# Selective-scan layer of a four-layer kernel: partitions of the scan hold (state row, sequence) instead of channels, and ScalarE carries the state from segment to segment

## The chip, the cores and the metric

One core of one Trainium2 chip. The metric is device time in microseconds of one execution of the whole program, the median of several runs. The program has one launch and runs four layers in a row, each of them starting after the one before it has stored its rows.

## The reference, cut to what matters

The four layers are a chunked state-space layer, a local attention layer, a selective-scan layer and a layer of routed experts. Only the third is touched. It works on B = 8 sequences of L = 1024 tokens with 128 model channels, 256 inner channels and 16 states for each channel:

```
xn = x * rsqrt(mean(x * x) + 1e-06) * norm_w
x_branch, gate = split(xn @ W_in.T)
xc = silu(causal_conv_4_taps(x_branch) + conv_b)
dt = soft_clamp(softplus(xc @ W_dt.T + b_dt), 0.001, 0.1, 0.5)
Bp, Cp = xc @ W_B.T, xc @ W_C.T
dA = exp(soft_clamp(dt[..., None] * A, -8.0, 8.0, 0.5))   # soft_clamp is a scaled tanh
dB = dt[..., None] * Bp[:, :, None, :]
def step(h, inp):                                         # h is (8, 256, 16)
    dA_t, dB_t, x_t, C_t, t = inp
    h = h * dA_t + dB_t * x_t[:, :, None]
    nrm = jnp.sqrt(jnp.sum(h * h, axis=(1, 2), keepdims=True))
    fac = jnp.minimum(20.0 / (nrm + 1e-08), 1.0)
    h = jnp.where(t % 10 == 0, h * fac, h)
    y = jnp.einsum('bdn,bn->bd', h, C_t) + D_param * x_t
    return (h, y)
out = x + 0.5 * sigmoid(residual_scale) * ((y * silu(gate)) @ W_out.T)
```

Every tenth step scales the whole state of a sequence by a factor that needs the norm over all its 256 x 16 values, so a stretch of ten steps (a segment) can't begin before the one ahead of it has ended and its norm is known.

## The kernel before

`scan_layer` has three parts. `scan_layer_rows` (engine blocks named c0) normalises the rows, stores them and leaves their transpose in SBUF as `xnT`. `scan_layer_blocks` (c1) does everything up to the product with W_out. `scan_layer_end` (c2) adds the residual.

c1 pads the time axis to 1040 steps, cuts it into segments of SEG = 10 steps and takes two segments as a block (BLK = 20): 52 blocks, 104 segments. The partitions are 128 channels, and there are K = 2 halves of them. The free axis of `decay` and `state` holds 256 rows (half, sequence, state), each with 11 columns: the state carried in, and ten steps. One scan instruction of VectorE (L1928) over 2816 elements computes a segment.

All engines have their own program, written out by hand as a function `step(blk, j)` that the loop `turns` calls for every block. Each engine runs its list strictly in order, and waits on semaphores that the others count up (`mark` adds one, `need` and `before` wait). Around one segment they do this:

- VectorE: the scan; the square and the sum of the last column (L1931, L1932); a copy of the norms (L1922); the products that feed the next segment (`inputs`, L1916, two of 1280 elements); then `carry`: three small operations that turn the norm into the factor (L1937 to L1939) and one that writes the scaled column into the next segment (L1942). Once in a block it also makes the softplus argument (L1893), dt * x (L1902) and the gate product (L1954).
- GpSimd: the power 0.5 of the norm (L1655), then the product of state and C in place (L1659, two of 1280 elements).
- TensorE: the norm as a product with ones (L1795); the sum over the 16 states as 16 products with the identity for each half (L1808) and D * x (L1809); and for later blocks the projections with the convolution folded into four taps (L1766), gate (L1769), dt (L1783), B and C (L1787) and the output projection (L1833).
- ScalarE, for each block: Silu of the projections (L1685, L1687), exponential and logarithm of the softplus (L1725, L1726), the clamp of dt (L1695, L1699), 32 tanhs of 160 elements straight into `decay` (L1707), two exponentials of 2560 elements in place (L1713), and the copies of B and C and of the output rows (L1721, L1722, L1734). The functions lie in different tables, and a change of table is an `ACT_TABLE_LOAD`.
- SyncE: B and C of a block go to DRAM (`spread`) and come back to all 128 partitions in one transfer (`rep`).

## Time and profile before

| | us |
|---|---|
| median of 3 runs | 5749.88 (5749.13 to 5767.27) |
| span of the profiled execution | 5737.1 |
| VectorE busy | 4150.7 (72%) |
| TensorE busy | 4240.0 (74%) |
| ScalarE busy | 2807.1 (49%) |
| GpSimd busy | 2173.8 (38%) |

The span runs from the first to the last instruction of the profiled execution. That execution was not timed as a run of its own; the median of the runs is 12.8 us above its span. The busy shares are means over four layers with different limits, so they say little about the third. That layer's c1 part lies between 3347.8 us and 5252.1 us of the span, 1904.3 us or a third of it.

### The profile page before, as it was taken

Reading aid. Unit: us, or ns where it says so; the run is one execution under the profiler, and the core shown is the slowest. Engines: PE = TensorE matmul, PEld = TensorE weight load, DVE = VectorE, ACT = ScalarE, POOL = GpSimd, SP = SyncE. Lnnn points to the kernel's source line nnn. Section 1 sums busy time; section 2 is a strip of 40 time slices with the busy share of each in tenths; the row PEclk is TensorE's granted clock in tenths of the full one; section 3 lists DMA queues with packets and bytes.
Section 4 is the critical chain, followed back from the end, with each engine's and each line's share of the span. In section 5 each row is a group of like instructions: output and inputs, shape, how many; then the busy total and the mean of one; then the engine's idle time right before and its main releaser. Section 6 shows DMA issues by size and latency. Waiting matters only on the chain. (4 is left out here: it accounts for less than half of the span.)

```text
span 5737.1 us, 83736 instructions
## 1 busy us (share of the span) xinstructions
PE 4240.0 (74%) x27706; PEld 3360.8 (59%) x27706; DVE 4150.7 (72%) x7570; ACT 2807.1 (49%) x5996; POOL 2173.8 (38%) x1370
## 2 busy tenths in 40 slices
PE   7888847777777777787777437777777777774587
PEld 4554535555555665565555337776777777774355
DVE  4555466666565666667666559999999999995688
ACT  4444434444444444454444255666666666660122
POOL 2433443333333333333333124444444444442233
PEclk9898878899899998899988767788888787885788
DMA  0000010000000000000000122222222222222200
GB/s 21 7 15 15 4 47 3 10 3 11 3 11 3 4 9 3 10 3 10 3 6 3 39 90 77 76 76 76 76 76 76 76 78 75 76 95 73 69 22 22
DMA packets 170114, 207.98 MB, mean 36 GB/s; under 512 B 50783, under 2 KB 161738, under 8 KB 163083
## 3 DMA queue, kind: packets, MB, share of 16 engines
q1 hardware_dynamic: 169867, 204.61, 10.9%
q8 instruction: 164, 2.69, 0.2%
q14 instruction: 83, 0.68, 0.0%
HBM read 174.10 MB, written 26.30 MB: 35 GB/s over the span
## 5 line engine op out<-in xcount | busy, mean ns | idle before, releaser
L1808 PE MATMUL c_bank<-c_state,c_ident 128*128 128x80 f32 x6528 | 834.3, 290 | 0.0
L1808 PEld LDWEIGHTS c_bank<-c_state,c_ident 128*128 128x128 f32 x6528 | 817.1, 207 | 18.6 <-issue 18.6
L1928 DVE TENSOR_TENSOR_SCAN c_state<-c_decay,c_state 128x2816 f32<-128x2816 f32 x104 | 626.6, 6025 | 21.6 <-ACT c_decay L1713 5.9
L1659 POOL TENSOR_TENSOR c_state<-c_state,c_rep 128x1280 f32<-128x1280 f32 x208 | 625.1, 3025 | 6.8 <-DVE c_state L1928 6.8
L1655 POOL TENSOR_TENSOR c_norm<-c_ssum,c_half_pow 128x8 f32<-128x8 f32 x103 | 238.7, 2317 | 1018.5 <-DVE c_ssum L1922 1018.5
L1707 ACT ACTIVATE c_decay<-c_dt,c_a_scale 128x160 f32<-128x160 f32 x1664 | 538.2, 421 | 5.2
L976 PE MATMUL b_bank<-b_w_qkv,b_hT 128*128 x768 | 438.6, 721 | 38.4 <-issue 24.6
L837 POOL TENSOR_TENSOR b_rstd<-b_var,b_minus_half 128x4 f32<-128x4 f32 x32 | 32.2, 1006 | 1070.1 <-DVE b_var L1136 1070.1
L911 ACT ACTIVATE b_probs<-b_shifted_s 128x512 f32<-128x512 f32 x256 | 161.3, 630 | 548.4 <-DVE b_shifted_s L1226 548.4
L1916 DVE TENSOR_TENSOR c_state<-c_rep,c_dtx 128x1280 f32<-128x1280 f32 x208 | 410.6, 2016 | 10.4 <-DVE c_dtx L1902 7.9
L966 PE MATMUL b_bank<-b_ident,b_rot 128*128 128x128 f32 x1024 | 167.0, 316 | 285.5 <-DVE b_rot L1200 285.5
L832 POOL TENSOR_TENSOR b_inv<-b_ss,b_minus_half 128x16 f32<-128x16 f32 x128 | 371.0, 2898 | 0.0
L1225 DVE TENSOR_REDUCE b_row_max<-b_bank 128x4 f32<-128x512 f32 x256 | 177.1, 692 | 251.5 <-PE b_bank L1000 179.9
L966 PEld LDWEIGHTS b_bank<-b_ident,b_rot 128*128 128x128 f32 x1024 | 133.7, 162 | 370.6 <-issue 352.5
L1795 PE MATMUL c_bank<-c_ssq,c_ones 128*128 128x8 f32 x206 | 52.4, 327 | 370.5 <-DVE c_ssq L1932 370.3
L976 PEld LDWEIGHTS b_bank<-b_w_qkv,b_hT 128*128 128x128 f32 x768 | 171.6, 237 | 239.3 <-issue 239.3
L825 POOL TENSOR_TENSOR b_rot_cos<-b_shifted_s,b_tab_now 128x512 f32<-128x512 f32 x128 | 178.3, 1393 | 342.6 <-ACT b_shifted_s L884 342.6
L1200 DVE TENSOR_TENSOR b_rot<-b_rot_sin,b_inv 128x1024 f32<-128x1024 f32 x128 | 267.6, 2090 | 50.0 <-issue 24.7
L1795 PEld LDWEIGHTS c_bank<-c_ssq,c_ones 128*128 128x128 f32 x206 | 43.7, 264 | 385.1 <-DVE c_ssq L1932 385.1
L1207 DVE TENSOR_REDUCE b_ss<-b_square 128x16 f32<-128x1024 f32 x128 | 156.2, 1220 | 133.0 <-ACT b_square L883 124.5
L1937 DVE TENSOR_SCALAR c_fac<-c_norm 128x8 f32<-128x8 f32 x103 | 239.0, 2321 | 10.0 <-POOL c_norm L1655 10.0
L1766 PE MATMUL c_bank<-c_xnT,c_w_conv 128*128 (+1 forms) x832 | 235.3, 471 | 14.4 <-DVE c_state L1882 14.4
(336 smaller groups left out, 10983.2 us busy)
## 6 DMA issues: line engine op xcount, KB each, us to landing
c_rep<-scan_spread SPq DMA_DIRECT2D x52, 2560.0 KB, 8.8
c_xt<-after_attention SPq DMA_DIRECT2D x16, 512.0 KB, 4.1
scan_out<-c_rows SPq DMA_DIRECT2D x104, 40.0 KB
a_xt<-in_x SPq DMA_DIRECT2D x8, 512.0 KB, 4.8
after_mamba<-a_yo SPq DMA_DIRECT2D x8, 512.0 KB, 3.5
b_xt<-after_mamba SPq DMA_DIRECT2D x8, 512.0 KB, 5.4
after_attention<-b_last_rows SPq DMA_DIRECT2D x8, 512.0 KB, 3.5
scan_rows<-c_xn SPq DMA_DIRECT2D x8, 512.0 KB, 3.9
```

Source lines behind the costliest of these rows:

```text
L832: inv_ready.mark(pool.tensor_tensor(inv[:, c % 2].rearrange("p a h -> p (a h)"), ss[:, c % 2].rearrange("p a h -> p (a h)"), minus_half[:] ...
L966: ins = pe.transpose(bank[6 + a][:, j * P:(j + 1) * P], rot[:, c % 2, a, 2 * j:2 * j + 2].rearrange("p h e -> p (h e)"), ident[:])
L976: ins = pe.matmul(bank[3 * (c % 2) + j][:], hT[:, c * P:(c + 1) * P], w_qkv[:, bass.ds(depth, 1), j].squeeze(1), start=True, stop=True)
L1200: rot_ready.mark(dve.tensor_tensor(rot[:, c % 2].rearrange("p a h e -> p (a h) e"), rot_sin[:, c % 2].rearrange("p a h e -> p (a h) e"), w ...
L1655: norm_ready.mark(pool.tensor_tensor(norm[:], ssum[:], half_pow[:], ALU.pow))
L1659: ins = pool.tensor_tensor(h, h, rep[:, k, 1, :, seg], ALU.mult)
L1707: ins = act.activation(d6[:, :, q, :, n, 1:1 + SEG], dt[:, q].rearrange("p b (s t) -> p s b t", s=2), ACT.Tanh, scale=a_scale[:, q, n:n + 1])
L1766: pe.matmul(bank[0][:, q * B * (1 + BLK):(q + 1) * B * (1 + BLK)], w_conv[:, j, q], xnT[:, :, bass.ds(blk * BLK + j, 1 + BLK)], start=(j = ...
L1808: pe.matmul(to, ident[:], s6[:, q, n, :, 0:SEG], start=(n == 0), stop=False)
L1916: ins = dve.tensor_tensor(to, rep[:, k, 0, :, seg], wide(dtx[:, k, q, :, seg * SEG:(seg + 1) * SEG], 2, [P, B, NS, SEG]), ALU.mult)
L1928: scan_ready.mark(dve.tensor_tensor_scan(h, decay[:, k, seg].rearrange("p r t -> p (r t)"), h, 0.0, ALU.mult, ALU.add))
L1937: own(dve.tensor_scalar(fac[:], norm[:], 1e-8, None, ALU.add))
```

## The change

Only c0 and c1 change; the other three layers and c2 do the same as before.

- The partitions of the scan are now the 16 states x 8 sequences = 128 rows (n, b), and the free axis holds the 256 channels with 11 columns each. A scan is still one instruction over 2816 elements, and there are still 104.
- A block has 40 steps, so four segments, and there are 26 blocks.
- ScalarE computes tanh(dt * A) as before with channels on partitions, now 32 tanhs of 320 elements for 40 steps, into `th`. TensorE transposes them (`decays_in`, 20 transposes for each segment, in five groups of four that alternate between two PSUM banks), and ScalarE takes each group from PSUM through the exponential into `decay` (`exps`, five of 512 elements).
- dt * x is computed by GpSimd, transposed by TensorE (`turn_dtx`), copied by ScalarE, and goes through DRAM so that each of the 128 partitions gets the 10 x 256 values of its sequence (`dtx_rep`, 1310 KB for each segment, in place of the 2560 KB for each block of 20 steps). B is one number for each partition and step and lies in PSUM (`b_of`).
- C is no longer multiplied in by GpSimd. It is spread into a small stationary matrix (`cpad`, `spots`), and ten products of TensorE, one for each step, with 32 (or 16) columns of weights and 256 moving columns of `state` read at a stride of 44 bytes, sum over the states (`outputs`). They go to three column groups of the array in turn. ScalarE copies the result (`rows_y`), TensorE turns it back to channels (`turn_y`), and the gate and W_out follow.
- The norm: ScalarE squares and sums the last column (`square`), TensorE adds over the rows of one sequence (`norms`, one column), VectorE takes the larger of it and 1 (`excess`), GpSimd raises it to -0.5 (`factor`, one element), and ScalarE writes the scaled column into the next segment (`carry`).
- c0 stores the transpose to DRAM instead of keeping it in SBUF, and c1 loads 40 steps and what the taps need at a time.

The core of the diff, where lines that return early at the ends of the sequence are left out:

```diff
-BLK = 2 * SEG
+BLK = 4 * SEG
...
+    PAIR = 2
+    NP = SEG // PAIR
+    PARTS = [(0, 4), (4, SEG)]
+    NU = len(PARTS)
...
+            def tanhs(blk, k, lo, hi):
+                for n in range(lo, hi):
+                    if n == 0:
+                        dt_ready.wait(act, blk, 1)
+                        t_tanh.wait(act, blk - 1, 0)
+                    q, m = divmod(n, NS)
+                    ins = act.activation(th[:, k, q, m], dt[:, k, q], ACT.Tanh, scale=a_scale[:, q, m:m + 1])
+                if hi == K * NS:
+                    th_ready.mark(ins)
...
+            def exps(blk, s):
+                scanned.wait(act, blk, s - 1)
+                for p in range(NP):
+                    t_tanh.wait(act, blk, s * NP + p + 1)
+                    exp_read.mark(act.activation(decay[:, s % 2, :, 1 + PAIR * p:1 + PAIR * (p + 1)].rearrange("p d t -> p t d"),
+                                                 tan_bank[(s + p) % 2][:].rearrange("p (t d) -> p t d", t=PAIR), ACT.Exp, scale=16.0))
...
+            def dtx_rows_in(blk, s):
+                t_dtx.wait(act, blk, s + 1)
+                if not isinstance(blk, int) or blk * SEGS + s >= 2:
+                    act.wait_ge(dtx_out[s % 2], blk * 32 + 16 * (s // 2))
+                dtxT_ready.mark(act.activation(dtxT[:, s % 2], dtxT_ps, ACT.Copy))
...
+            def square(blk, s):
+                scanned.wait(act, blk, s + 1)
+                sq_ready.mark(act.activation(squares[:], state[:, s % 2, :, SEG], ACT.Square, scale=1.0 / 20.0, accum_out=ssq[:, 0:1]))
...
+            def carry(blk, s):
+                fac_ready.wait(act, blk, s + 1)
+                mm_y.wait(act, blk, s)
+                carried.mark(act.activation(state[:, (s + 1) % 2, :, 0], state[:, s % 2, :, SEG], ACT.Identity, scale=fac[:, 0:1]))
...
+            def step(blk, j):
+                for s in range(SEGS):
+                    nxt, at = (s + 1) // SEGS, 8 * ((s + 1) % SEGS)
+                    def some(lo, hi):
+                        tanhs(blk + 1 + nxt, (j + 1 + nxt) % 2, at + lo, at + hi)
+                    exps(blk + nxt, (s + 1) % SEGS)
+                    if s == 2:
+                        softplus(blk + 2)
+                        for q in range(K):
+                            x_in(blk + 3, (j + 3) % RING, q)
+                        gate_in(blk + 3, (j + 3) % RING, 0)
+                        clamp_tanh(blk + 2, j % 2)
+                    some(0, 3)
+                    if s == 0:
+                        bc_in(blk + 2)
+                    dtx_rows_in(blk, s + 3)
+                    out(blk, s - 3)
+                    if s == 2:
+                        gate_in(blk + 3, (j + 3) % RING, 1)
+                    some(3, 6)
+                    rows_y(blk, s - 1)
+                    square(blk, s)
+                    some(6, 8)
+                    carry(blk, s)
...
+            def decays_in(blk, k, s):
+                th_ready.wait(pe, blk, 1)
+                for p in range(NP):
+                    exp_read.wait(pe, blk, s * NP + p - 1)
+                    to = tan_bank[(s + p) % 2][:].rearrange("p (t q d) -> p t q d", t=PAIR, q=K)
+                    for t in range(PAIR):
+                        for q in range(K):
+                            ins = pe.transpose(to[:, t, q], th[:, k, q, :, :, s * SEG + PAIR * p + t].rearrange("p n b -> p (n b)"), ident[:])
+                    t_tanh.mark(ins)
...
+            def outputs(blk, s):
+                scanned.wait(pe, blk, s + 1)
+                cpad_ready.wait(pe, blk, s + 1)
+                yrow_ready.wait(pe, blk, s)
+                for i in range(4):
+                    for g in range(3):
+                        t = 4 * g + i
+                        if t < SEG:
+                            m = 32 if g < 2 else 16
+                            ins = pe.matmul(y_dtx[32 * g:32 * g + m, 0:K * P], cpad[:, s % 2, t, 0:m], state[:, s % 2, :, t],
+                                            start=(i == 0), stop=(i == (3 if g < 2 else 1)))
+                mm_y.mark(ins)
...
+            def turn_y(blk, j, s):
+                yrow_ready.wait(pe, blk, s + 1)
+                yg_ready.wait(pe, blk, s)
+                rows_ready.wait(pe, blk, s - 1)
+                over_ready.wait(pe, blk, s + 2 if there(blk, s + 2) else NSEG - 1 - blk * SEGS)
+                for q in range(K):
+                    pe.matmul(yT_ps[:, q, 0:TOK], yrow[:, q * P:(q + 1) * P], ident[:, 0:TOK], start=True, stop=False)
+                    ins = pe.matmul(yT_ps[:, q, 0:TOK], d_diag[:, q], xc[:, j, q, :, s * SEG:(s + 1) * SEG].rearrange("p b t -> p t b"),
+                                    start=False, stop=True)
+                t_y.mark(ins)
...
+            def norms(blk, s):
+                sq_ready.wait(pe, blk, s + 1)
+                over_ready.wait(pe, blk, s)
+                rows_ready.wait(pe, blk, s - 2)
+                mm_norm.mark(pe.matmul(mix[:, 0:1], same_b[:], ssq[:], start=True, stop=True))
...
+            def step(blk, j):
+                for s in range(SEGS):
+                    nxt, prev = (s + 1) // SEGS, -1 if s == 0 else 0
+                    decays_in(blk + nxt, (j + nxt) % 2, (s + 1) % SEGS)
+                    if s == 0:
+                        for m in range(K):
+                            project_dt(blk + 2, (j + 2) % RING, m)
+                    elif s == 2:
+                        project_gate(blk + 3, (j + 3) % 2, 0)
+                    outputs(blk, s - 1)
+                    if s == 0:
+                        project_bc(blk + 2, (j + 2) % RING)
+                    turn_dtx(blk, s + 3)
+                    late = -1 if s < 2 else 0
+                    turn_y(blk + late, (j + late) % RING, (s - 2) % SEGS)
+                    project_out(blk, s - 3)
+                    if s == 1:
+                        for q in range(K):
+                            project_x(blk + 3, (j + 3) % 2, q)
+                    elif s == 2:
+                        project_gate(blk + 3, (j + 3) % 2, 1)
+                    norms(blk, s)
...
+            def inputs(blk, j, s, part):
+                if part == 0:
+                    if s == 0:
+                        take_b(blk, j)
+                    dve.wait_ge(dtx_in[s % 2], blk * 32 + 16 * (s // 2) + 16)
+                    mm_y.wait(dve, blk, s - 1)
+                lo, hi = PARTS[part]
+                at = j * BLK + s * SEG
+                u_ready.mark(dve.tensor_tensor(state[:, s % 2, :, 1 + lo:1 + hi].rearrange("p d t -> p t d"), dtx_rep[:, s % 2, lo:hi],
+                                               wide(b_of[:, at + lo:at + hi], 2, [P, hi - lo, K * P]), ALU.mult))
...
+            def scan(blk, s):
+                exp_read.wait(dve, blk, s * NP + NP)
+                u_ready.wait(dve, blk, s * NU + NU)
+                carried.wait(dve, blk, s)
+                h = state[:, s % 2].rearrange("p d t -> p (d t)")
+                scanned.mark(dve.tensor_tensor_scan(h, decay[:, s % 2].rearrange("p d t -> p (d t)"), h, 0.0, ALU.mult, ALU.add))
...
+            def excess(blk, s):
+                mm_norm.wait(dve, blk, s + 1)
+                over_ready.mark(dve.tensor_scalar(over[:], mix[:, 0:1], 1.0, None, ALU.max))
...
+            def factor(blk, s):
+                over_ready.wait(pool, blk, s + 1)
+                carried.wait(pool, blk, s)
+                fac_ready.mark(pool.tensor_tensor(fac[:], over[:], minus_half[:], ALU.pow))
```

How the order on two engines moves. ScalarE's list before, for one block of two segments (c_ marks the tiles of this layer):

```order
L1685 ACTIVATE c_xc<-c_bank,c_conv_b 128x168 x2
L1687 ACTIVATE c_sg<-c_bank 128x320
L1695 ACTIVATE c_soft<-c_soft,c_dt_shift 128x320
L1699 ACTIVATE c_dt<-c_soft,c_dt_mid 128x320
L1707 ACTIVATE c_decay<-c_dt,c_a_scale 128x2x8x10 x32
L1713 ACT_TABLE_LOAD
L1713 ACTIVATE c_decay<-c_decay 128x256x10 x2
L1721 ACTIVATE c_bc<-c_bank 16x160
L1722 ACTIVATE c_bc<-c_bank 16x160
L1725 ACTIVATE c_soft<-c_soft 128x320
L1726 ACT_TABLE_LOAD
L1726 ACTIVATE c_soft<-c_soft 128x320
```

After the change, ScalarE from the exponentials of the second segment of a block to its carry, a segment without work for later blocks:

```order
L1857 ACTIVATE c_decay<-c_tan 128x2x256 x5
L1847 ACTIVATE c_th<-c_dt,c_a_scale 128x320 x3
L1866 ACTIVATE c_dtxT<-c_y_dtx 80x256
L1874 ACTIVATE c_rows<-c_mix 80x128
L1847 ACTIVATE c_th<-c_dt,c_a_scale 128x320 x3
L1894 ACTIVATE c_yrow<-c_y_dtx 80x256
L1880 ACTIVATE c_squares,c_ssq<-c_state 128x256
L1847 ACTIVATE c_th<-c_dt,c_a_scale 128x320 x2
L1887 ACTIVATE c_state<-c_state,c_fac 128x256
```

The square and the carry, which were VectorE's, now stand at the end of every segment's list of ScalarE, and the tanhs are cut into pieces between them. In the third segment of each block this follows the exponentials:

```order
L1857 ACTIVATE c_decay<-c_tan 128x2x256 x5
L1826 ACTIVATE c_soft<-c_soft 128x640
L1828 ACT_TABLE_LOAD
L1828 ACTIVATE c_soft<-c_soft 128x640
L1804 ACT_TABLE_LOAD
L1804 ACTIVATE c_xc<-c_in,c_conv_b 128x328 x2
L1812 ACTIVATE c_sg<-c_in 128x320
L1834 ACTIVATE c_soft<-c_soft,c_dt_shift 128x640
L1837 ACTIVATE c_dt<-c_soft,c_dt_mid 128x640
L1847 ACTIVATE c_th<-c_dt,c_a_scale 128x320 x3
```

All of a block's gates, softplus and clamp stand there in one piece, ahead of that segment's square. TensorE's list before, for one block, from a norm to the next segment's outputs:

```order
L1795 MATMUL c_bank<-c_ssq,c_ones 128x8
L1783 MATMUL c_bank<-c_xc,c_w_dt 128x160 x4
L1787 MATMUL c_bank<-c_xc,c_w_bc 16x160 x4
L1808 MATMUL c_bank<-c_state,c_ident 128x80 x16
L1809 MATMUL c_bank<-c_xc,c_d_diag 128x80
L1808 MATMUL c_bank<-c_state,c_ident 128x80 x16
L1809 MATMUL c_bank<-c_xc,c_d_diag 128x80
L1795 MATMUL c_bank<-c_ssq,c_ones 128x8
```

And after the change, TensorE's list for the last segment of a block:

```order
L2007 MATMUL c_tan<-c_ident,c_th 128x128 x20
L2032 MATMUL c_y_dtx<-c_state,c_cpad 32x256 x2
L2032 MATMUL c_y_dtx<-c_state,c_cpad 16x256
L2032 MATMUL c_y_dtx<-c_state,c_cpad 32x256 x2
L2032 MATMUL c_y_dtx<-c_state,c_cpad 16x256
L2032 MATMUL c_y_dtx<-c_state,c_cpad 32x256 x4
L2017 MATMUL c_y_dtx<-c_ident,c_dtx 80x128 x2
L2045 MATMUL c_mix<-c_ident,c_yrow 128x80
L2046 MATMUL c_mix<-c_xc,c_d_diag 128x80
L2045 MATMUL c_mix<-c_ident,c_yrow 128x80
L2046 MATMUL c_mix<-c_xc,c_d_diag 128x80
L2056 MATMUL c_mix<-c_w_out,c_yg 80x128 x2
```

The norm (L2065) follows as the last row of the segment, where before it was the first: the transposes for the next segment and the outputs of the one before stand ahead of it.

## Rows read from the trace of the kernel before

**Rows 1.** Windows: us, busy us (count) of each engine, PEclk, DMA share, GB/s.
```profile
core 0: us, PE busy (x) PEld busy (x) DVE busy (x) ACT busy (x) POOL busy (x), PEclk, DMA share, GB/s
3347.80:3394.30 46.50, 19.61 (x92) 16.61 (x92) 8.17 (x22) 25.44 (x54) 0.10 (x1) 0.68 0.26 85
3394.30:5222.10 1827.80, 1383.64 (x9298) 1300.20 (x9298) 1692.42 (x1282) 1145.84 (x2393) 854.85 (x309) 0.81 0.21 76
5222.10:5252.10 30.00, 21.02 (x110) 19.95 (x109) 8.06 (x7) 0.76 (x2) 5.77 (x2) 0.67 0.02 5
```

**Rows 2.** Waits in that window: total us, times, longest.
```profile
POOL c_norm L1655 <- DVE c_ssum L1922: 1018.5, 103, 54.4
PE c_bank L1795 <- DVE c_ssq L1932: 370.3, 92, 16.3
```

**Rows 3.** Groups of VectorE in that window: busy us, mean ns | idle.
```profile
L1928 DVE TENSOR_TENSOR_SCAN c_state<-c_decay,c_state 128x2816 f32<-128x2816 f32 x104 | 626.6, 6025 | 21.6 <-ACT c_decay L1713 5.9 <-DVE c_state L1942 5.9
L1937 DVE TENSOR_SCALAR c_fac<-c_norm 128x8 f32<-128x8 f32 x103 | 239.0, 2321 | 10.0 <-POOL c_norm L1655 10.0
L1931 DVE TENSOR_TENSOR c_sq<-c_state 128x256 f32<-128x256 f32 x103 | 63.0, 612 | 3.5
L1902 DVE TENSOR_TENSOR c_dtx<-c_dt,c_xc 128x320 f32<-128x320 f32 x51 | 24.6, 482 | 0.0
```

**Rows 4.** Timeline of VectorE: start us, duration.
```profile
3360.34 0.27 DVE L1882 MEMSET c_state<- 128x256 f32 x1 [0.17 <-issue]
...
3933.21 2.89 DVE L1916 TENSOR_TENSOR c_state<-c_rep,c_dtx 128x1280 f32<-128x1280 f32 x2
```

**Rows 5.** A contiguous fill of VectorE, first layer, groups by form.
```profile
L547 DVE MEMSET a_state<- 64x256 f32 x8 | 2.2, 272 | 0.9
```

**Rows 6.** Groups of ScalarE in the window of rows 1.
```profile
L1707 ACT ACTIVATE c_decay<-c_dt,c_a_scale 128x160 f32<-128x160 f32 x1632 | 527.9, 421 | 5.2
L1726 ACT ACT_TABLE_LOAD x51 | 65.4, 1283 | 0.9
```

**Rows 7.** Timeline of ScalarE in the second layer, reading PSUM.
```profile
934.58 0.60 ACT L882 ACTIVATE b_square<-b_bank 128x512 f32<-128x512 f32 x1 [4.44 <-PE b_bank L976]
935.07 0.59 ACT L883 ACTIVATE b_square<-b_bank 128x512 f32<-128x512 f32 x1
```

**Rows 8.** Timeline of TensorE, second layer (xN counts passes).
```profile
1500.64 0.69 PE L1025 MATMUL b_bank<-b_v_own,b_probsT 128*64 128x65 f32 x16
...
1502.39 0.60 PE L1037 MATMUL b_bank<-b_ident,b_o_rows 128*128 128x128 f32 x4
```

**Rows 9.** Timeline of TensorE in c1.
```profile
3372.61 2.55 PE L1766 MATMUL c_bank<-c_xnT,c_w_conv 128*128 128x168 f32 x16
...
3904.71 3.73 PE L1808 MATMUL c_bank<-c_state,c_ident 128*128 128x80 f32 x32
...
3932.71 0.39 PE L1795 MATMUL c_bank<-c_ssq,c_ones 128*128 128x8 f32 x2 [1.49 <-DVE c_ssq L1932]
```

**Rows 10.** Windows of TensorE alone: us, busy (count), PEclk, DMA share, GB/s.
```profile
3908.00:3912.00 4.00, 0.67 (x7) 0.93 0.00 0
3912.00:3916.00 4.00, 1.10 (x4) 0.50 0.00 0
3916.00:3918.00 2.00, 2.00 (x8) 0.50 0.00 0
5198.00:5226.00 28.00, 28.00 (x134) 0.50 0.01 4
```

**Rows 11.** GpSimd's powers on 4 and 8 elements for each partition.
```profile
L837 POOL TENSOR_TENSOR b_rstd<-b_var,b_minus_half 128x4 f32<-128x4 f32 x32 | 32.2, 1006 | 1070.1 <-DVE b_var L1136 1070.1
...
L234 POOL TENSOR_TENSOR a_rstd<-a_var,a_minus_half 128x8 f32<-128x8 f32 x24 | 39.3, 1636 | 107.2 <-DVE a_var L487 107.2
```

**Rows 12.** The page's part on DMA: count, KB each, us from issue to landing.
```profile
c_rep<-scan_spread SPq DMA_DIRECT2D x52, 2560.0 KB, 8.8
```

**Rows 13.** c0's fill of the padded transpose.
```profile
L1440 DVE MEMSET c_xnT<- 128x8352 f32 x1 | 7.0, 7018 | 7.1 <-issue 7.1
```

811 lines of the change are left out of this document (436 added, 375 removed).

## The prediction

> **What bounds the kernel now.** I read the windows first, then the waits, then the groups of each engine. The stretch from the first scan to the last takes 1827.80 us [rows 1] for 104 scans, so 103 intervals of 17.75 us. VectorE is busy for 1692.42 us of it, 93%; ScalarE for 63%, GpSimd for 47%. The list of waits agrees: GpSimd waits 1018.5 us for VectorE's copy of the norms, and TensorE 370.3 us for VectorE's sums [rows 2]; VectorE's scan itself waits 21.6 us in all [rows 3]. VectorE is the bound, with the scan at 6.03 us in every 17.75 us, and the factor for the next segment is VectorE's too (L1937 alone 2.32 us a time, beside a busy GpSimd) [rows 3].
>
> **The change, part by part.** The scans stay. What VectorE keeps for a segment is the scan 6.03, the products L1916 in two parts (2560 elements as before, 2.89 for both when nothing runs beside them [rows 4], say 3.0) and 0.9 of small things: the clamp of one column, half a gate product, a quarter of the argument. That is 9.9 us, and square, sum, carry and the three factor operations leave it. So VectorE is no longer the bound unless everything else is under 9.9 us, and the question is the loop that now closes through ScalarE and TensorE. From the order: ScalarE can't run ahead, because square and carry end each segment's list, and the square waits for the scan, the carry for the norm. TensorE's norm stands behind that segment's transposes and outputs. So I lay one segment out in order of time, from one square to the next.
>
> Prices. An exponential of 512 elements from PSUM follows the one before it after 0.49 [rows 7]. A tanh of 160 elements takes 527.9/1632 = 0.32 [rows 6]; from the same slope as rows 7 (0.49 - 0.32 for 352 elements) one of 320 elements takes about 0.40, not less, and I use 0.46 with its handoffs. A transpose of 128 columns takes 0.60/4 = 0.15 with its start, about 0.11 in a run [rows 8]; a pass of 80 columns 3.73/32 = 0.117 and one of 168 columns 2.55/16 = 0.16 [rows 9], so 0.043/88 = 0.49 ns for each further column. A product makes two passes. By this slope a pass of 256 columns takes 0.20 and one of 328 takes 0.24; I use 0.22 and 0.28, since no row is that long. The sixteen passes with 64 columns of weights took 0.69 for 65 columns, 0.043 each [rows 8], well under half of the 0.117 of a full one, so passes to different column groups overlap, at least two at a time.
>
> The open price is the stride. `outputs` reads `state[:, :, t]`, 256 elements 44 bytes apart, and `decays_in` reads `th` at a stride of 160 bytes as weights. Nothing that TensorE reads before is like it in cost terms: L1808 reads ten neighbours at a time. On VectorE a strided read costs: the square of 256 elements at 44 bytes takes 612 ns where 320 contiguous ones take 482 [rows 3]. Less a start of 149 that is 1.81 ns for each element against 1.04, so 0.77 more. A strided write doesn't cost: the fill of 256 elements at 44 bytes takes 0.27, as a contiguous one of 256 does (272 ns) [rows 4, 5]. So `decay` and `inputs`, which write with strides, stay at the plain price. For TensorE's reads the bounds are nothing, and 0.77 ns for each element and pass. I take the upper one, since the row on a strided read is nearer to it than any contiguous row: an output pass then takes 0.22 + 256 x 0.77 ns = 0.42, and 20 passes two at a time 4.2 (without it 2.2); a transpose 0.21 (without it 0.11).
>
> The Trainium skill ("Advanced Engine Details and Errata", "SBUF Cachelines") says that SBUF is read in lines of 16 bytes and that each line must be hit at least twice in a row for full speed. By that rule both strides lose, being longer than a line; L1931 agrees for VectorE [rows 3], and no row here shows it for TensorE. The skill's "TensorE: Matmul & The Clock Gate" (Part 3, packing small matmuls) gives three column tiles together a speedup of 2.38. By that figure the passes without a stride would take 20 x 0.22 / 2.38 = 1.85 and not 2.2, or 36 us less over 104 segments; no run here shows three groups.
>
> A plain segment then, along the loop:
> - square (0.85, with the sum read out), norm 0.39 [rows 9], clamp 0.17, a power, carry 0.7. The power takes 1006 ns for four and 1636 for eight elements [rows 11], 0.158 for each, so 0.53 for one. With the handoffs, and with two tanhs under it, 3.1 from the start of the square to the end of the carry.
> - exponentials and transposes in turns: two of the five groups already stand in their banks by the carry; the first exponential, 0.49, frees one, and three groups of four transposes take 3 x 4 x 0.21 = 2.5: 3.0.
> - TensorE then: outputs 4.2, two transposes of dt * x 0.3, `turn_y` 0.9, W_out 0.5, handoff 0.2: 6.1.
> - ScalarE behind that: rows copied 0.27, three tanhs 1.4, `rows_y` 0.3 with a handoff: 2.05. Then the next square.
>
> The sum is 3.1 + 3.0 + 6.1 + 2.05 = 14.25. The other tanhs, the copy of dt * x, the scan (6.03) and the inputs lie beside it: the scan starts at the carry and ends before the next square. GpSimd's large products are gone, and of what is left only the factor is waited for. The transfer of 1310 KB for each segment is half of one that took 8.8 us [rows 12], and is asked for three segments ahead, some 19 us before the inputs need it with two buffers; I cost it at nothing. If that cover went, what it takes above about 19 us would be added to each segment.
>
> A block of four segments adds what is done once: the first segment dt, B and C on TensorE (12 passes x 0.28 = 3.4); the second 16 passes of taps, most of them beside the square's wait (0.5); the third ScalarE's piece, an exponential, a logarithm, three Silus and the clamp on 328 to 640 elements with two tables of 1.28 [rows 6], 6.9 in all, of which TensorE's outputs cover the most (2.7 left); the fourth the third table (0.8). So 4 x 14.25 + 3.4 + 0.5 + 2.7 + 0.8 = 64.4 for a block, 16.1 for a segment.
>
> 103 x 16.1 = 1658 against 1827.8, so 170 less. The lead-in of 46.5 us [rows 1] grows by 25: 40 tanhs for 32 (40 x 0.46 - 32 x 0.32 = 8), three blocks of 40 steps projected ahead of the first scan (84 passes x 0.28 = 23 for some 15), ScalarE's gates and softplus on twice the steps (5), and the way of dt * x through DRAM (4, half of rows 12). The tail behind the last scan, 30.0 - 6.0 = 24 us [rows 1, 3], is mostly products at the low clock; outputs 4.2 and the short way through `rows_y`, `turn_y`, gate, W_out and store make about 10: 14 less. c0 loses a fill of 7.0 us [rows 13], of which 3 were hidden by the first load, and gains the last store of the transpose, about 4: nothing. Together 170 - 25 + 14 = 159 less. The span of 5737.1 becomes 5578, and with the 12.8 us by which the median stands above it 5591; I say 5590.
>
> **The rivals.**
> - *The stride costs TensorE nothing.* Outputs take 2.2, so 4.1 with what follows, and the transposes end by the third exponential, 1.8: a plain segment comes to 3.1 + 1.8 + 4.1 + 2.05 = 11.0. A block has 4 x 11.0 and 9.5 (what it adds once, with the third segment's piece less covered), 53.5, so 13.4 for a segment, and 103 x 13.4 = 1380. That is 448 less, 437 with the ends: 5313, and up to 5430 where the clock dips now and then. For it: L1808 reads columns of ten with a jump and shows no mark of it, and the weights load beside a pass [rows 9]. Against: L1931.
> - *The clock falls for part of the time.* At 3912 to 3916 us TensorE was at half clock (0.50, the 1.2 GHz level) behind four microseconds with 0.67 busy, and while it then worked without a gap for two microseconds it still stood at 0.50; from 5198 to 5226 us it stayed there for 28 us without a gap [rows 10]. Over the stretch the mean is 0.81 [rows 1]. The new loop has TensorE wait for ScalarE in each segment. With a third of the segments at the low level, a third of the next case's 3.7 us is added: 17.3, and 5715.
> - *Slower: the low level throughout.* Of TensorE's 9 us on the loop the passes themselves double, the stride's share and the handoffs don't: about 3.7 more, 19.8 for a segment, 103 x 19.8 = 2039, 211 more, with the ends 5972. For it: the last row of rows 10. Against: TensorE is busy 76% of the stretch now, and would be for a like share after. The turning point is 17.6 for a segment, 1.5 above my sum.
> - *Slower: strided passes of different column groups don't overlap.* If the reads of `state` share one path, outputs take 20 x 0.42 = 8.4, 4.2 more. ScalarE's piece then covers a little more of it in the third segment, so 3.8 for each: 19.9, and 5980. It decides from 5.7 us of outputs.
> - *No change*, where errors in the sum meet the turning point.
>
> **How the numbers follow.** Mine 0.40; no cost of the stride 0.27; partly low clock 0.12; low throughout 0.09; no overlap 0.09; no change 0.03. What measurements of this kernel can tell from no change is about 0.3%, 17 us. Faster takes the first three, 0.79, less a hundredth for the edge of the third: 0.78; same 0.03; slower 0.19. The range goes down to the second case, 5310, and up past the third with its width, 5790; both slower cases, 0.18, lie outside. Mine alone would span 5530 to 5650.
>
> **What the profile of the changed kernel would show.** VectorE's share of the stretch falls from 93% to about 60%, its longest wait being at L1928 for the carry; scans start 16 us apart, longer ones where a block's third segment stands. L2032's ten products take 4.2 us in a run (2.2 or 8.4 in the rivals); L2007's twenty end 3 to 4 us after they begin; ScalarE waits at L1874 or L1894 for TensorE, not TensorE for ScalarE. The granted clock stands above 0.8. It would be wrong if ScalarE's handoffs cost more than the rows say (there are some fifteen for each segment), or if a wait on `dtx_rep` appeared at the inputs.

## The result and the profile after

| | before | after |
|---|---|---|
| median | 5750.45 us (4 runs, 5749.13 to 5767.27) | 5689.06 us (4 runs, 5683.74 to 5696.82) |
| span of the profiled execution | 5737.1 | 5683.6 |
| ratio | | 0.9891, 95% interval 0.9866 to 0.9916 |

The change makes the kernel 61 us faster, 1.1%, where I forecast 160 us and 5590. The sign was right and 5689 lies inside my range of 5310 to 5790, but the gain is 0.4 of the one forecast, so the size was wrong.

First the ends of the stretch, from VectorE's timeline (start, duration): its first and its last scan.

```profile
3425.43 6.02 DVE L2154 TENSOR_TENSOR_SCAN c_state<-c_decay,c_state 128x2816 f32<-128x2816 f32 x1 [11.03 <-ACT c_decay L1857]
...
5189.51 6.03 DVE L2154 TENSOR_TENSOR_SCAN c_state<-c_decay,c_state 128x2816 f32<-128x2816 f32 x1
```

The 103 intervals take 1764.1 us, 17.13 each, against 1827.8 and 17.75 [rows 1]: 64 less. The lead-in grows by 31 (first scan at 3425.4 for 3394.3) and what follows the last scan's start shrinks by 21 (494.1 for 515.0). 64 - 31 + 21 is the 54 by which the spans differ. Each end was off by 6 or 7 us (31 for 25, 21 for 14), but in sum they cost 10 us where 11 were forecast, so the miss lies between the scans: 17.13 us for each segment where I had 16.1.

Windows over that stretch, as in [rows 1]:

```profile
core 0: us, PE busy (x) PEld busy (x) DVE busy (x) ACT busy (x) POOL busy (x), PEclk, DMA share, GB/s
3425.40:5189.50 1764.10, 1310.38 (x6478) 801.42 (x6480) 1158.68 (x586) 1295.87 (x2202) 177.63 (x304) 0.78 0.39 86
```

VectorE falls from 93% to 66%, so it is no longer the bound. ScalarE and TensorE now share 73 and 74%, and neither is full: they take turns. The granted clock's mean is 0.78, not above 0.8. The waits between 3400 and 5160 us say the same (total, times, longest):

```profile
DVE c_over L2160 <- PE c_mix L2065: 423.5, 100, 6.6
...
PE c_mix L2065 <- ACT c_squares L1880: 269.7, 77, 5.8
...
PE c_tan L2007 <- ACT c_decay L1857: 155.7, 218, 2.6
...
ACT c_dtxT L1866 <- PE c_y_dtx L2017: 101.8, 55, 3.0
...
ACT c_rows L1874 <- PE c_mix L2056: 77.3, 75, 1.1
...
ACT c_decay L1857 <- PE c_tan L2007: 59.5, 175, 3.2
```

TensorE waits for ScalarE's square and exponentials (425 us), ScalarE for TensorE's products and transposes (239 us in these rows). Now one fourth segment of a block cut into the four phases of the forecast: from the square to the end of the carry; from there (behind a table load of 1.28 us) to the first product of outputs; to the copy of the rows; to the next square (columns as in the windows above).

```profile
4170.26:4173.27 3.01, 1.82 (x8) 1.74 (x9) 1.59 (x2) 2.42 (x6) 1.03 (x2) 0.50 0.13 35
4174.56:4179.04 4.48, 3.09 (x12) 2.15 (x12) 4.48 (x3) 4.03 (x5) 0.00 (x0) 0.50 0.60 151
4179.04:4184.68 5.64, 5.60 (x35) 2.69 (x34) 3.56 (x3) 2.69 (x6) 0.72 (x1) 0.94 0.53 113
4184.68:4186.47 1.79, 0.00 (x0) 0.00 (x0) 0.20 (x1) 1.79 (x6) 0.00 (x0) 1.00 0.00 0
```

Forecast were 3.1, 3.0, 6.1 and 2.05. Three phases come in under it, the second takes 4.5 instead of 3.0. Its rows on ScalarE and on TensorE (timeline):

```profile
4174.58 2.00 ACT L1857 ACTIVATE c_decay<-c_tan 128x512 f32<-128x512 f32 x2
4176.86 2.02 ACT L1857 ACTIVATE c_decay<-c_tan 128x512 f32<-128x512 f32 x2 [0.28 <-PE c_tan L2007]
```

```profile
4175.70 2.04 PE L2007 MATMUL c_tan<-c_ident,c_th 128*128 128x128 f32 x8 [1.70 <-ACT c_decay L1857]
4177.99 1.12 PE L2007 MATMUL c_tan<-c_ident,c_th 128*128 128x128 f32 x4 [0.25 <-ACT c_decay L1857]
4179.04 3.81 PE L2032 MATMUL c_y_dtx<-c_state,c_cpad 128*32 128x256 f32 x20
```

Each exponential of 512 elements takes 1.0 us, twice the 0.49 of [rows 7], and each group of four transposes also 1.0. The groups of the whole stretch (busy, mean ns):

```profile
L1857 ACT ACTIVATE c_decay<-c_tan 128x512 f32<-128x512 f32 x510 | 514.5, 1087 | 60.1 <-PE c_tan L2007 59.5
...
L2146 DVE TENSOR_TENSOR c_state<-c_dtx_rep,c_b_of 128x1536 f32<-128x1536 f32 x101 | 291.7, 2888 | 0.0
L2146 DVE TENSOR_TENSOR c_state<-c_dtx_rep,c_b_of 128x1024 f32<-128x1024 f32 x102 | 202.2, 1982 | 192.9 <-PE c_y_dtx L2032 176.7 <-DMA c_dtx_rep<-scan_dtx 16.3
```

VectorE's products take 1.9 ns for each element too, against 1.1 in [rows 4]. What both have in common is a result written 44 bytes apart; whether that is the cause is for the experiments.

For TensorE's clock, windows of TensorE alone (us, busy, clock), in the transposes of two segments and in the outputs:

```profile
4175.70:4179.00 3.30, 3.05 (x12) 0.50 0.80 202
4179.04:4182.80 3.76, 3.76 (x22) 0.90 0.79 169
...
4223.10:4224.30 1.20, 1.19 (x11) 1.00 0.00 0
```

Behind a wait for the square the transposes run at half clock, 0.25 us each. Behind the second segment's sixteen passes of taps, where TensorE never stood still, eight take 1.12 us, 0.14 each, and the exponentials follow each other with hardly a wait:

```profile
4223.18 1.12 PE L2007 MATMUL c_tan<-c_ident,c_th 128*128 128x128 f32 x8
```

```profile
4224.82 3.86 ACT L1857 ACTIVATE c_decay<-c_tan 128x512 f32<-128x512 f32 x4
```

Four of them take 3.86 us even there. So the second phase would stay near 4 us at full clock, an estimate from this one segment. The outputs take 3.8 us at nearly full clock.

One more cost stands in no forecast. The loop has four blocks in its body and jumps back four times. At each jump TensorE stands 3.4 to 3.65 us before its next transposes and waits for nothing that the profile shows, and that interval takes 22 to 24 us where its like takes 19.7. In the list of waits:

```profile
PE c_tan L2007 <- issue: 14.0, 4, 3.6
```

That is 14.0 us in all. Its cause stays open.

### The profile page after: what moved, and what is told of

It reads as the page before. It is cut to its first block and busy times, and to the rows that moved or that the text cites. A ratio compares the mean times of both kernels' runs of the same rounds, so it can differ in the third digit from the quotient of the medians.

```text
span 5683.6 us, 79283 instructions
## 1 busy us (share of the span) xinstructions
PE 4160.4 (73%) x24862; PEld 2844.2 (50%) x24862; DVE 3607.3 (63%) x6871; ACT 2980.5 (52%) x5835; POOL 1502.2 (26%) x1371
## 5 line engine op out<-in xcount | busy, mean ns | idle before, releaser
L2007 PE MATMUL c_tan<-c_ident,c_th 128*128 128x128 f32 x2080 | 488.2, 399 | 198.1 <-ACT c_decay L1857 159.2
L2146 DVE TENSOR_TENSOR c_state<-c_dtx_rep,c_b_of 128x1024 f32<-128x1024 f32 x208 | 506.3, 2435 | 194.3 <-PE c_y_dtx L2032 178.0
L1857 ACT ACTIVATE c_decay<-c_tan 128x512 f32<-128x512 f32 x520 | 524.8, 1087 | 60.9 <-PE c_tan L2007 60.0
L2007 PEld LDWEIGHTS c_tan<-c_ident,c_th 128*128 128x128 f32 x2080 | 364.4, 214 | 296.3 <-ACT c_decay L1857 254.6
L1847 ACT ACTIVATE c_th<-c_dt,c_a_scale 128x320 f32<-128x320 f32 x832 | 404.1, 550 | 0.0
L2032 PE MATMUL c_y_dtx<-c_state,c_cpad 128*32 128x256 f32 (+1 forms) x2080 | 394.0, 628 | 3.8 <-DVE c_state L2154 3.8
L1768 POOL TENSOR_TENSOR c_cpad<-c_spot,c_bcs 128x320 f32<-128x320 f32 x104 | 75.4, 725 | 995.7 <-PE c_y_dtx L2032 995.7
L2160 DVE TENSOR_SCALAR c_over<-c_mix 128x1 f32<-128x1 f32 x103 | 16.3, 158 | 427.3 <-PE c_mix L2065 427.3
L2065 PE MATMUL c_mix<-c_ssq,c_same_b 128*128 128x1 f32 x206 | 47.8, 301 | 273.5 <-ACT c_squares L1880 273.5
L2032 PEld LDWEIGHTS c_y_dtx<-c_state,c_cpad 128*32 128x32 f32 (+1 forms) x2080 | 108.2, 129 | 235.5 <-issue 230.8
```

The source lines that it names most:

```text
L1847: ins = act.activation(th[:, k, q, m], dt[:, k, q], ACT.Tanh, scale=a_scale[:, q, m:m + 1])
L1857: exp_read.mark(act.activation(decay[:, s % 2, :, 1 + PAIR * p:1 + PAIR * (p + 1)].rearrange("p d t -> p t d"), tan_bank[(s + p) % 2][:].r ...
L2007: ins = pe.transpose(to[:, t, q], th[:, k, q, :, :, s * SEG + PAIR * p + t].rearrange("p n b -> p (n b)"), ident[:])
L2032: ins = pe.matmul(y_dtx[32 * g:32 * g + m, 0:K * P], cpad[:, s % 2, t, 0:m], state[:, s % 2, :, t], start=(i == 0), stop=(i == (3 if g < 2 ...
L2146: u_ready.mark(dve.tensor_tensor(state[:, s % 2, :, 1 + lo:1 + hi].rearrange("p d t -> p t d"), dtx_rep[:, s % 2, lo:hi], wide(b_of[:, at ...
```

## Experiments

Their ratios are to the kernel before, run on the same chip beside each; that of the changed kernel is 0.9891. The changed kernel itself was not run beside them. Before had a median of 5750 us beside the changed kernel and of 5727 to 5733 beside the experiments, so medians and traces of two kernels can differ by up to 0.4%, some 20 us, with no difference in the kernels. Each comparison gives the mean interval from scan to scan too, 17.13 us in the changed kernel; 103 times the difference is the change in the stretch. By the ratios each gain is some 20 us smaller than by the intervals, and a difference under about 0.2 us in the interval shows nothing. The edits are cut to their core, without indentation; A, B and C are the cases of each expectation.

**A contiguous write for the exponentials.** The fill of the decay tile's first column moves with it.

```diff
-decay[:, s % 2, :, 1 + PAIR * p:1 + PAIR * (p + 1)].rearrange("p d t -> p t d")
+decay[:, s % 2].rearrange("p d t -> p (d t)")[:, 256 + 512 * p:256 + 512 * (p + 1)]
```

> Only the place of ScalarE's five exponentials for each segment changes: 512 elements in one contiguous piece of the decay tile, where the changed kernel writes them 44 bytes apart (the decays then stand in the wrong places). Theory A, a strided write costs ScalarE: the exponentials follow each other after 0.49 us as in rows 7 and not after 1.00, the phase from the carry to the first product of outputs shrinks from 4.5 to about 3.5 us (0.49 and then three groups of four transposes of 0.25 at the low clock), and the whole is 103 us faster than the changed kernel's 5689, about 5585. Rival B, they are slow because they read what TensorE has just written, or because of the function: they stay at 1.0 and the time at 5689. Rival C, the carry's strided write and the clock are all that matters: exponentials at 0.49, but the time moves by under 20 us, since the transposes set the pace.

Ratio 0.9720 (0.9691 to 0.9748), 5570.14 us, mean interval 15.95. The group of the exponentials:

```profile
L1857 ACT ACTIVATE c_decay<-c_tan 128x512 f32<-128x512 f32 x515 | 292.2, 593 | 128.3 <-PE c_tan L2007 128.0
```

A: 593 ns with its start, two in a row 1.07 us, and 1.17 us less for each segment, 121 us in the trace and 98 by the ratios. The stride of the write alone had cost ScalarE half of each exponential and the kernel as much as my forecast was off (99 us). The phase from the carry to the outputs, which begins at this exponential of ScalarE and ends at these passes of TensorE, takes 3.5 us for 4.5:

```profile
4217.62 1.07 ACT L1857 ACTIVATE c_decay<-c_tan 128x512 f32<-128x512 f32 x2
...
4221.10 1.53 PE L2032 MATMUL c_y_dtx<-c_state,c_cpad 128*32 128x256 f32 x7
```

ScalarE waits twice as long for the transposes now (128 us for 60): twelve of them take 2.92 us at the low clock and fill most of that phase.

**A contiguous read for outputs.**

```diff
-state[:, s % 2, :, t]
+state[:, s % 2].rearrange("p d t -> p (d t)")[:, 256 * t:256 * (t + 1)]
```

> The ten products of outputs read 256 neighbouring elements of the state tile where the changed kernel reads 256 elements 44 bytes apart (the sums are then over wrong elements). Theory A, the stride costs TensorE: the run of 20 passes falls from 3.8 us to 1.9 to 2.2, and the time by 103 x 1.7 = 175 us to about 5515. Rival B, the passes are slow for another reason, three column groups in turn or the low clock: they stay at 3.8 and the time at 5689.

Ratio 0.9731 (0.9706 to 0.9755), 5574.35 us, mean interval 16.02. One run of outputs there:

```profile
4205.02 1.92 PE L2032 MATMUL c_y_dtx<-c_state,c_cpad 128*32 128x256 f32 x20
```

A in the mechanism, with 1.92 us for 3.8; in time 1.1 us for each segment and not 1.7, mostly because the third segment (18.14 for 18.06) hides its outputs under ScalarE's piece, while the first, second and fourth gain 2.0, 0.9 and 1.5. The price that I had put on TensorE's strided read stands, and the contiguous run of 1.92 us lies nearer to the 1.85 that the prediction gave beside its sum than to its 2.2.

**Contiguous weights for the transposes.**

```diff
-th[:, k, q, :, :, s * SEG + PAIR * p + t].rearrange("p n b -> p (n b)")
+th[:, k, q].rearrange("p n b t -> p (n b t)")[:, P * (s * SEG + PAIR * p + t):P * (s * SEG + PAIR * p + t + 1)]
```

> The transposes of decays_in take 128 neighbouring elements of the tanh tile as their weights where the changed kernel takes elements 160 bytes apart (again the wrong values). Theory A, only the granted clock makes them slow, 0.14 us at full and 0.25 at half clock, as the same row shows after a dense stretch: nothing changes, the time within 15 us of 5689. Rival B, a strided weight load costs: four transposes fall from 1.0 to about 0.6 us, and the time by 3 x 0.4 x 103 = 120 us to about 5570.

Ratio 0.9903 (0.9879 to 0.9927), 5674.31 us, mean interval 16.93. Eight transposes behind a dense stretch and behind a wait for the square, in that kernel:

```profile
4213.08 1.07 PE L2007 MATMUL c_tan<-c_ident,c_th 128*128 128x128 f32 x8
...
4231.68 1.96 PE L2007 MATMUL c_tan<-c_ident,c_th 128*128 128x128 f32 x8 [0.39 <-ACT c_th L1847]
```

The same 1.1 and 2.0 as with strided weights (1.12 and 1.97). So A: a strided weight load costs nothing at the low clock and 0.05 us for a run of four or eight at the full one, 0.0 to 0.2 us for a segment, and what makes 0.25 us of a transpose is the clock. I had priced a number near it, 0.21, with the wrong cause. The 15 us by which this median is lower, and the 0.20 us in the interval, are within what the chips differ by.

**A contiguous write for VectorE's products.**

```diff
-u_ready.mark(dve.tensor_tensor(state[:, s % 2, :, 1 + lo:1 + hi].rearrange("p d t -> p t d"), dtx_rep[:, s % 2, lo:hi],
+u_ready.mark(dve.tensor_tensor(dtx_rep[:, s % 2, lo:hi], dtx_rep[:, s % 2, lo:hi],
...
-scanned.mark(dve.tensor_tensor_scan(h, decay[:, s % 2].rearrange("p d t -> p (d t)"), h, 0.0, ALU.mult, ALU.add))
+scanned.mark(dve.tensor_tensor_scan(h, decay[:, s % 2].rearrange("p d t -> p (d t)"), decay[:, s % 2].rearrange("p d t -> p (d t)"), 0.0, ALU.mult, ALU.add))
```

> VectorE's products for the next segment are written back in place, contiguously, where the changed kernel writes them 44 bytes apart into the state tile; the scan takes the decays as its second operand too (so the recurrence is another). Theory A, the strided write is what makes the products of 1024 and 1536 elements take 2.00 and 2.89 us: they fall to about 1.1 and 1.65, and as VectorE is off the loop through ScalarE and TensorE the time stays within 15 us of 5689. Rival B, their operand in PSUM makes them slow: 2.00 and 2.89 stay. Rival C, VectorE is on the loop: the time falls by the 2.1 us for each segment that they save, 200 us.

Median 5688.45 us against 5689.06, mean interval 17.09 against 17.13; the ratio, 0.9936 (0.9915 to 0.9957), is higher than the changed kernel's because before ran faster beside it. The groups:

```profile
L2146 DVE TENSOR_TENSOR c_dtx_rep<-c_dtx_rep,c_b_of 128x1536 f32<-128x1536 f32 x102 | 177.9, 1744 | 0.0
L2146 DVE TENSOR_TENSOR c_dtx_rep<-c_dtx_rep,c_b_of 128x1024 f32<-128x1024 f32 x102 | 124.5, 1221 | 294.4 <-PE c_y_dtx L2032 278.5 <-DMA c_dtx_rep<-scan_dtx 15.9
```

A: 1744 and 1221 ns for 2888 and 1982, and no time won. VectorE pays for a strided write as well, 0.75 ns for each element, but it has room.

**Runs of four elements.** TensorE places four steps of a channel side by side in PSUM, and ScalarE writes them as runs of four (16 bytes). The fifth exponential of a segment writes runs of two. It computes the same.

```diff
+def run_of(p):
+    if p < 4:
+        return 4 * (p // 2), 4, slice((p % 2) * P, (p % 2 + 1) * P)
+    return 8, 2, slice(0, K * P)
...
+    view = bank_as(bank, count)
+    if p < 4:
+        return [(p % 2, first + t, view[:, :, t]) for t in range(count)]
...
-exp_read.mark(act.activation(decay[:, s % 2, :, 1 + PAIR * p:1 + PAIR * (p + 1)].rearrange("p d t -> p t d"),
-                             tan_bank[(s + p) % 2][:].rearrange("p (t d) -> p t d", t=PAIR), ACT.Exp, scale=16.0))
+exp_read.mark(act.activation(decay[:, s % 2, rows_of, 1 + first:1 + first + count], bank_as(tan_bank[(s + p) % 2], count), ACT.Exp, scale=16.0))
...
+for q, t, to in run_parts(p, tan_bank[(s + p) % 2]):
+    ins = pe.transpose(to, th[:, k, q, :, :, s * SEG + t].rearrange("p n b -> p (n b)"), ident[:])
```

> The transposes fill each PSUM bank so that four steps of one channel stand side by side (TensorE writes every fourth element), and the exponential writes runs of four neighbours, 16 bytes, into the decay tile; the fifth of a segment writes runs of two. Nothing is left out. Theory A, what costs in a strided write is a new place for every element: the exponentials of 512 elements follow each other after some 0.5 to 0.6 us instead of 1.00, and the time comes near that of the contiguous write, 80 to 118 us below 5689. Rival B, any gap costs, or TensorE's spread writes cost what is won: exponentials at 1.0, or transposes above 0.25, and the time within 20 us of 5689 or above.

Ratio 0.9729 (0.9713 to 0.9745), 5570.70 us, mean interval 16.04.

```profile
L1873 ACT ACTIVATE c_decay<-c_tan 128x512 f32<-128x512 f32 x495 | 321.9, 679 | 114.7 <-PE c_tan L2020 114.3
```

The 679 ns are a mean over both kinds. One segment's third to fifth exponential, the last with runs of two:

```profile
4196.93 0.67 ACT L1873 ACTIVATE c_decay<-c_tan 128x512 f32<-128x512 f32 x1 [0.68 <-PE c_tan L2020]
4197.78 0.67 ACT L1873 ACTIVATE c_decay<-c_tan 128x512 f32<-128x512 f32 x1 [0.19 <-PE c_tan L2020]
4198.80 0.76 ACT L1873 ACTIVATE c_decay<-c_tan 128x512 f32<-128x512 f32 x1 [0.35 <-PE c_tan L2020]
```

A. An exponential takes 0.67 us with runs of four and 0.76 with runs of two, where a contiguous write takes 0.59 and single elements 1.09, and nearly the whole gain is kept. The runs still stand 44 bytes apart, so what costs is mainly that every single element goes to a new place. TensorE's spread writes into PSUM cost nothing that shows: eight transposes take 1.95 us at the low clock with either layout.

The Trainium skill ("Advanced Engine Details and Errata", "SBUF Cachelines") asks for at least two hits on a line of 16 bytes. By that rule runs of four should be near full speed and single elements not, and the trace agrees for ScalarE's writes (0.67 and 1.09 us, against 0.59). Single elements lose for VectorE's writes too (2888 ns against 1744) and for what TensorE moves (3.8 us against 1.9). The weight loads here don't follow it (1.97 us against 1.96). That section doesn't tell reads from writes; the prediction had held it against reads alone.

**Fillers for the clock.**

```diff
+if there(blk + nxt, (s + 1) % SEGS):
+    exp_read.wait(pe, blk + nxt, (s + 1) % SEGS * NP + NP)
+    for _ in range((11, 0, 20, 11)[s]):
+        pe.matmul(tan0[:, 0:64], ident[:], ident[:, 0:64], start=True, stop=True)
 norms(blk, s)
```

> TensorE fills its wait for the square with products that nobody reads (11 of 64 columns behind the first and the fourth segment's output projection, 20 behind the third's), so that it doesn't stand still there. Theory A, the low clock in the transposes costs: behind the fillers the granted clock is 1.0, four transposes take 0.56 instead of 1.0, the phase from carry to outputs falls from 4.5 to 3.6 us in three segments of four, and the time by 0.9 x 78 = 70 us. Rival B, the exponentials at 1.0 us each set that phase: it stays above 4.2 and the time within 20 us. Rival C, the fillers end later than the square and hold up the norm: slower.

Ratio 0.9896 (0.9864 to 0.9928), 5671.1 us (four runs, 5647 to 5687), mean interval 16.94, 18 us below the changed kernel and within what the chips differ by: B. The first eight transposes then take 1.12 us instead of 1.95, but they lie in front of the carry. The twelve that count follow exponentials of 1.0 us, and behind those waits TensorE takes 0.25 for each again, as in this segment:

```profile
4194.65 1.12 PE L2007 MATMUL c_tan<-c_ident,c_th 128*128 128x128 f32 x8
4197.41 2.05 PE L2007 MATMUL c_tan<-c_ident,c_th 128*128 128x128 f32 x8 [1.64 <-ACT c_decay L1857]
```

**The carry back on VectorE.**

```diff
-carried.mark(act.activation(state[:, (s + 1) % 2, :, 0], state[:, s % 2, :, SEG], ACT.Identity, scale=fac[:, 0:1]))
+carried.mark(dve.tensor_scalar(state[:, (s + 1) % 2, :, 0], state[:, s % 2, :, SEG], fac[:, 0:1], None, ALU.mult))
```

> VectorE writes the carried column, ahead of its second part of the inputs, and ScalarE no longer does (that part of the change is undone). Theory A, the loop runs through ScalarE's list: its wait for the factor and the 0.67 us of the carry fall out of it, 1.0 to 1.2 us for each segment, and the time falls by 100 to 120 us. Rival B, the loop then hangs on VectorE: carry 0.6 and inputs 2.9 ahead of the scan, and the square waits for the scan's end; the time stays within 20 us or rises. Rival C, TensorE's transposes at the low clock take the place of the wait: half of it, 50 us.

Ratio 0.9759 (0.9743 to 0.9775), 5590.28 us, mean interval 16.15: 0.98 us less for each segment, A. This part of the change costs 76 us by the ratios and 100 by the interval. VectorE's carry takes 0.71 us, hardly less than ScalarE's 0.77, but ScalarE's list has neither the carry nor the wait for the factor any more (83 us in 100 segments of the changed kernel).

**One column group.**

```diff
-m = 32 if g < 2 else 16
-ins = pe.matmul(y_dtx[32 * g:32 * g + m, 0:K * P], cpad[:, s % 2, t, 0:m], state[:, s % 2, :, t],
-                start=(i == 0), stop=(i == (3 if g < 2 else 1)))
+m = 32
+ins = pe.matmul(y_dtx[0:m, 0:K * P], cpad[:, s % 2, t, 0:m], state[:, s % 2, :, t],
+                start=(i == 0 and g == 0), stop=(i == 3 and g == 1))
```

> All ten products of outputs go to one column group of 32, where the changed kernel spreads them over three (the ten steps are then summed into one another). Theory A, passes of different groups overlap even with strided reads: the run of 20 passes grows from 3.8 us to at least 8 (0.42 or more for a pass), and the time by 103 x 4.5 = 460 us. Rival B, the strided reads of state share one path, and the groups bring nothing: 3.8 stays, and 5689.

Ratio 1.0815 (1.0797 to 1.0833), 6195.11 us, mean interval 21.94.

```profile
4198.28 9.17 PE L2032 MATMUL c_y_dtx<-c_state,c_cpad 128*32 128x256 f32 x20
```

A: a strided pass of 256 columns takes 0.46 us by itself, where I had 0.42, and three groups make 0.19 of it, 2.4 times faster, where I had counted two. The clock is 0.90 in both runs of outputs. The rival in which they don't overlap is out, and without overlap the kernel would be slower than before.

**The y rows copied by VectorE.**

```diff
-yrow_ready.mark(act.activation(yrow[0:TOK], y_ps, ACT.Copy))
...
+if there(blk, s + 4):
+    dtxT_ready.wait(dve, blk, s + 5)
+t_y.wait(dve, blk, s)
+yrow_ready.mark(dve.tensor_copy(yrow[0:TOK], y_ps))
```

> VectorE copies the y rows, behind its first part of the inputs, and ScalarE doesn't (that part of the change is undone). Theory A, the copy stands in ScalarE's list between the last product of outputs and the square: 0.27 us for each segment fall out of the loop, 28 us. Rival B, VectorE's copy comes late, since it waits there for ScalarE's copy of dt * x too, and TensorE's next outputs or turn wait for it: no change or slower.

Ratio 0.9888 (0.9853 to 0.9923), 5673.52 us, mean interval 16.87. From the copy of the rows to the square ScalarE now takes 1.52 us in a fourth segment, for 1.79, so the copy did fall out of its list. The mean interval falls by 0.26 us, 27 us over the stretch, as A has it; but run e3, with nothing taken from the path, shows 0.20, and the timed ratio can't tell this kernel from the changed one. What the copy costs the kernel is not shown.

**dt projected in TensorE's gap.** `project_dt` moves from ahead of outputs to behind `project_out`, in the first segment of a block.

```diff
-if s == 0:
-    for m in range(K):
-        project_dt(blk + 2, (j + 2) % RING, m)
...
 outputs(blk, s - 1)
...
 project_out(blk, s - 3)
+if s == 0:
+    for m in range(K):
+        project_dt(blk + 2, (j + 2) % RING, m)
```

> In the first segment of a block TensorE projects dt behind the output projection, where it waits 2.6 us for the square in any case, and not ahead of outputs. Theory A, the 3.9 us that its eight passes take there at the low clock leave the loop: the interval of that segment falls from 19.6 to about 16.3 and the time by 26 x 3.3 = 85 us. Rival B, the norm then waits for the passes and VectorE's argument comes late for the clamp: half of it or less.

Ratio 0.9777 (0.9735 to 0.9819), 5615.20 us (four runs, 5588 to 5621). The first segment's mean interval falls from 19.55 to 16.75, the other three stay within 0.33, and the mean of all falls from 17.13 to 16.34, 81 us over the stretch: A. By the ratios it is 65.

**Together**: runs of four, the carry on VectorE and dt in the gap in one kernel, and in a second one also fillers in the third and fourth segment:

```diff
+if there(blk + nxt, (s + 1) % SEGS):
+    exp_read.wait(pe, blk + nxt, (s + 1) % SEGS * NP + NP)
+    for _ in range((0, 0, 18, 11)[s]):
+        pe.matmul(tan0[:, 0:64], ident[:], ident[:, 0:64], start=True, stop=True)
```

> Runs of four neighbours for the exponentials, the carry on VectorE, and dt projected in TensorE's gap, together. Theory A, with the exponentials short and the carry gone TensorE sets the loop: 20 transposes at the low clock 5.0, outputs 3.8, the rest 1.8, ScalarE's copies and tanhs 1.8, square and norm 1.3, so 13.7 for a plain segment against 14.95; with the gap's 85 us that is 130 + 85 less, about 5475. Rival B, the three add up: 118 + 99 + 85 = 302 less, 5387. Rival C, VectorE with strided products, carry and scan in one line (0.6 + 2.9 + 0.3 + 6.0 + 2.0) becomes the bound: above 5520.

> The same with fillers on TensorE while it waits for the square in the third and fourth segments (18 and 11 products of 64 columns that nobody reads). Theory A, the clock holds and the transposes, which set the loop now, take 0.14 in place of 0.25 in most segments: 12 x 0.11 = 1.3 us less in half of the segments or more, 70 us or more below the kernel without fillers. Rival B, as with the fillers alone the clock comes back and ScalarE or VectorE sets the pace: under 20 us.

Ratios 0.9456 (0.9424 to 0.9488), 5420.91 us, and 0.9402 (0.9369 to 0.9436), 5391.13 us; mean intervals 14.47 and 14.22. The first lies between A and B, 273 us below the changed kernel in the trace where the three parts alone sum to 294. The second raises the granted clock of the stretch (0.93 for 0.87) and wins 26 us more in the trace, nearer to B. One segment in four has a new limit, which VectorE's timeline of the first kernel shows:

```profile
4193.95 6.03 DVE L2166 TENSOR_TENSOR_SCAN c_state<-c_decay,c_state 128x2816 f32<-128x2816 f32 x1
4199.88 1.98 DVE L2151 TENSOR_TENSOR c_state<-c_dtx_rep,c_b_of 128x1024 f32<-128x1024 f32 x1
4202.11 0.16 DVE L2172 TENSOR_SCALAR c_over<-c_mix 128x1 f32<-128x1 f32 x1 [0.25 <-PE c_mix L2070]
4202.92 0.71 DVE L2159 TENSOR_SCALAR c_state<-c_state,c_fac 128x256 f32<-128x256 f32 x1 [0.65 <-POOL c_fac L1791]
4203.54 2.92 DVE L2151 TENSOR_TENSOR c_state<-c_dtx_rep,c_b_of 128x1536 f32<-128x1536 f32 x1
```

This is a block's second segment. VectorE waits only 0.25 us for the norm and 0.65 for the factor: it is the bound again, at 12.6 us, and both kernels have 12.6 there. Its strided products, free in the changed kernel, stand on that segment's path; no run takes their stride away there. In the other three VectorE still waits for the norm (1.3 to 3.9 us in the block that follows), and the first, third and fourth still take 15.5, 15.8 and 14.0. The second kernel, 6% below before, is the fastest here.

## Why the prediction was wrong in size

- VectorE leaves the bound and the loop closes through ScalarE and TensorE: right.
- Phase by phase the plain segment was 3.1, 3.0, 6.1, 2.05; measured 3.0, 4.5, 5.6, 1.8. **The failed step is "A strided write doesn't cost", by which the exponentials into `decay` were left "at the plain price" of 0.49 us.** They took 1.0 us each, and the phase from the carry to the outputs 4.5 us for 3.0. Written contiguously they fall to 593 ns for 1087, that phase to 3.5 us, and the interval by 1.17 us, from 17.13 to 15.95, where the sum had 16.1. I had the price from a fill of 256 elements [rows 4, 5], which takes 0.27 us with or without the stride. Why a fill doesn't show what an exponential and a product pay stays open.
- This one price is as large as the whole miss, and that is partly luck, since other errors nearly cancel. In a steady block, away from the loop's jump, the intervals are 19.7, 15.2, 18.5 and 16.1 us, 69.5 for the 64.4 of the sum. The second phase adds 1.5 in each segment, 6.0; the other three phases give back 0.85 in each, 3.4; what is done once in a block took 9.9 for 7.4. The last three blocks, which have little left to project, bring the mean of all down to 68.5.
- The same price was wrong for VectorE (4.9 us for 3.0) and cost nothing there, as its cover of some 4 us held.
- The stride on what TensorE moves was right: 0.46 us for 0.42 estimated from VectorE's row. The overlap of column groups was better than assumed, so outputs took 3.8 for 4.2, and this hid a little of the miss.
- The stride on weights was wrong in cause. The transposes took their 0.25 us through the clock, 0.04 more than priced. Twelve of them, 0.5 us, are the part of the second phase that the contiguous write did not give back. So the rival with the low clock for a part of the time came true in that phase. Its 17.3 us and 5715 lie nearer to the measured 17.13 and 5689 than my own sum does, but by luck: it knew of no strided write. The two slower rivals did not come true: the clock is 0.78 in the mean, and the column groups overlap. Nor did the one in which TensorE's stride costs nothing.
- Once-per-block items: the first segment adds 4.8 us in the steady blocks (3.4 forecast, the dt passes at low clock), the second 0.2 (0.5), the third 3.6 (2.7), the fourth 1.2 (0.8). The loop's four jumps add 14.0 us that the sum did not have.
- Of the signs, the outputs' 3.8 us came near the 4.2. Others failed. VectorE is busy 66% and not 60, and waits for the norm (423.5 us), not for the carry. The longest intervals are the first segments', not the third's. The twenty transposes end 6.2 us after they begin, not 3 to 4. The clock is 0.78 and not above 0.8. TensorE waits for ScalarE more than ScalarE for TensorE.
- The transfers and the scan: right. Only the first product waited for `dtx_rep`, 16.3 us in the lead-in. The ends were right in sum alone.
